# Memory scan: bfloat16 parts read by stride out of float32 tiles, the history written by ScalarE, the first output term in half the matmuls

## The edit

The new function `top` views the upper 16 bits of each float32 of a tile as a bfloat16 with a step of two, that is of four bytes from one number to the next; it is the number truncated, not rounded. Tiles `h_now`, `dy_now`, `coef_y` and `coef_h` become float32 and hold the full number, its remainder after truncation, and the remainder of that. PE reads all three by `top`. The instructions that only made a bfloat16 copy, or a float32 one beside it, go, and so do the tiles `coef`, `coef_rest`, `now_rest` and `dy_pad`.

`silu` writes h into `h_now` alone. ACT copies it into the history after each sigmoid and counts that in the new semaphore `h_stored`, for which POOL's `prod`, DVE's `silu` and `gradient_chunk`, and the work between chunks wait. POOL's `prod`, `hg` and `hs` read the present h from `h_now`, where its 32 numbers stand side by side.

`b0_f` loses its half of zeros: the two output halves stand side by side in one 128-wide weight, so 16 columns (two blocks of sequences) go through one matmul, and `first_y` takes 12 matmuls of 16 columns where it took 24 of 8. DVE reads of the result the half that belongs.

```diff
+def top(x):
+    x = x.bitcast(BF16)
+    return x[(*(slice(None) for _ in x.shape[:-1]), slice(1, None, 2))]
...
-        b0_f, b0_t = bf("b0_f", [128, 3, 2, 2, 128]), bf("b0_t", [128, 3, FH])
-        h_now, dy_now = bf("h_now", [128, 2, 3, 4 * QB]), bf("dy_now", [128, 2, 3, 2 * QB])
+        b0_f, b0_t = bf("b0_f", [128, 3, 2, 2, DM]), bf("b0_t", [128, 3, FH])
+        h_now, dy_now = sb("h_now", [128, 2, 3, 4 * QB]), sb("dy_now", [128, 2, 3, 2 * QB])
...
                             pool.wait_ge(h_ready, 2 * t + g + 1)
-                            now = hist_h[:, c % 2, :, :, i:i + 1].rearrange("p a (c b) s -> p a c b s", c=2)[:, :, :, QB * g:QB * (g + 1), :]
+                            pool.wait_ge(h_stored, 2 * t if i else 2 * t + g + 1)
+                            now = h_now[:, g, 0, :].rearrange("p (a c b) -> p a c b", a=2, c=2).unsqueeze(4)
...
-                            h = h_at(hist_h, g, c, i)
-                            P.tensor_tensor(quads(hg[:, g, :]), h, quads(sg[:, g, :]), ALU.mult)
-                            P.tensor_tensor(quads(hs[:, g, :]), h, quads(sg[:, g, :]), ALU.add).then_inc(pool_step, 1)
+                            P.tensor_tensor(hg[:, g, :], h_now[:, g, 0, :], sg[:, g, :], ALU.mult)
+                            P.tensor_tensor(hs[:, g, :], h_now[:, g, 0, :], sg[:, g, :], ALU.add).then_inc(pool_step, 1)
...
                                 A(sg[:, g, :], z[:, g, :], ACT.Sigmoid).then_inc(sg_ready, 1)
+                                act.wait_ge(h_ready, 2 * (c * NC + 2 * i + k) + g + 1)
+                                A(h_at(hist_h, g, c, 2 * i + k), quads(h_now[:, g, 0, :]), ACT.Copy).then_inc(h_stored, 1)
...
-                            for n, (a, b2, (w, m)) in enumerate((a, b2, p) for a in range(2) for b2 in range(2) for p in PAIRS):
-                                mm = MM(first_y(g), b0_f[:, w, a, b2, :], now(a, b2, m), start=n == 0, stop=n == 23)
+                            for n, (a, (w, m)) in enumerate((a, p) for a in range(2) for p in PAIRS):
+                                mm = MM(first_y(g), b0_f[:, w, a, :, :].rearrange("p c m -> p (c m)"), top(h_now[:, g, m, 2 * a * QB:2 * (a + 1) * QB]), start=n == 0, stop=n == 11)
...
-                        hi, mid, lo = (parts[:, g, w, 0:c, :] for w in range(3))
-                        full, rest = coef[:, g, 0:c, :], coef_rest[:, g, 0:c, :]
-                        V.tensor_tensor(hi, score(g)[:, 0:c, :], wm[:, k, g, 0:c, :], ALU.mult)
+                        full, rest, lo = (parts[:, g, w, 0:c, :] for w in range(3))
                         s.mark(V.tensor_tensor(full, score(g)[:, 0:c, :], wm[:, k, g, 0:c, :], ALU.mult))
                         beside[0]()
                         dve.wait_ge(step, s.base + s.n)
-                        V.tensor_tensor(mid, full, hi, ALU.subtract)
-                        s.mark(V.tensor_tensor(rest, full, hi, ALU.subtract))
+                        s.mark(V.tensor_tensor(rest, full, top(full), ALU.subtract))
                         beside[1]()
                         dve.wait_ge(step, s.base + s.n)
-                        V.tensor_tensor(lo, rest, mid, ALU.subtract).then_inc(coef_ready, 1)
+                        V.tensor_tensor(lo, rest, top(rest), ALU.subtract).then_inc(coef_ready, 1)
...
-                        V.tensor_tensor(h_at(hist_h, g, c, i), quads(z[:, g, :]), quads(sg[:, g, :]), ALU.mult).then_inc(h_ready, 1)
-                        hi, mid, lo = (h_now[:, g, w, :] for w in range(3))
-                        V.tensor_tensor(hi, z[:, g, :], sg[:, g, :], ALU.mult).then_inc(step, 1)
...
+                        full, rest, lo = (h_now[:, g, w, :] for w in range(3))
+                        if t >= 1:
+                            dve.wait_ge(h_stored, 2 * t + g - 1)
+                        V.tensor_tensor(full, z[:, g, :], sg[:, g, :], ALU.mult).then_inc(h_ready, 1)
                         dve.wait_ge(h_ready, 2 * t + g + 1)
-                        V.tensor_tensor(quads(mid), h_at(hist_h, g, c, i), quads(hi), ALU.subtract)
-                        s.link(V.tensor_tensor(quads(now_rest[:, g, :]), h_at(hist_h, g, c, i), quads(hi), ALU.subtract))
-                        V.tensor_tensor(lo, now_rest[:, g, :], mid, ALU.subtract).then_inc(parts_ready, 1)
+                        s.link(V.tensor_tensor(rest, full, top(full), ALU.subtract))
+                        V.tensor_tensor(lo, rest, top(rest), ALU.subtract).then_inc(parts_ready, 1)
...
-                            V.scalar_tensor_tensor(dy_pad[h, g, b2, :], ysum[h, g, :], 2.0 / DM, rest[h, g, :], ALU.mult, ALU.add)
                             V.scalar_tensor_tensor(dy_now[h, g, 0, b2 * QB:(b2 + 1) * QB], ysum[h, g, :], 2.0 / DM, rest[h, g, :], ALU.mult, ALU.add)
...
-                        V.tensor_tensor(dy_now[:, g, 1, :], full, dy_now[:, g, 0, :], ALU.subtract)
-                        s.mark(V.tensor_tensor(now_rest[:, g, 0:2 * QB], full, dy_now[:, g, 0, :], ALU.subtract))
+                        s.mark(V.tensor_tensor(dy_now[:, g, 1, :], dy_now[:, g, 0, :], top(dy_now[:, g, 0, :]), ALU.subtract))
...
+                        dve.wait_ge(h_stored, 2 * t if t > c * NC else 2 * t + g + 1)
```

More of the change, by code:

```diff
@@ L1381, in memory_scan @@
         own = sb("own", [128, QB])
-        coef, coef_rest = sb("coef", [128, 2, NCH - 1, 2 * QB]), sb("coef_rest", [128, 2, NCH - 1, 2 * QB])
-        coef_y, coef_h = bf("coef_y", [128, 2, 3, NCH - 1, 2 * QB]), bf("coef_h", [128, 2, 3, NCH - 1, 2 * QB])
+        coef_y, coef_h = sb("coef_y", [128, 2, 3, NCH - 1, 2 * QB]), sb("coef_h", [128, 2, 3, NCH - 1, 2 * QB])
         room = H_room[:, :, :].rearrange("p b d -> p (b d)")
@@ L1399, in memory_scan @@
         score_y = lambda g: ps[:, g, 128:128 + (NCH - 1) * 2 * QB].rearrange("p (c j) -> p c j", c=NCH - 1)
-        first_y = lambda g: ps[:, g, 256:256 + QB]
+        first_y = lambda g: ps[:, g, 256:256 + 2 * QB]
         first_h = lambda g: ps[:, g, 320:320 + 4 * QB]
@@ L1423, in memory_scan @@
         summed, zprod_ready, dz_ready, pool_step, wm_ready = sem("summed"), sem("zprod_ready"), sem("dz_ready"), sem("pool_step"), sem("wm_ready")
-        turned, h_kept, dz_kept, base_done, base_added, g_masked = (sem(n) for n in ("turned", "h_kept", "dz_kept", "base_done", "base_added", "g_masked"))
+        turned, h_stored, dz_kept, base_done, base_added, g_masked = (sem(n) for n in ("turned", "h_stored", "dz_kept", "base_done", "base_added", "g_masked"))
         def split_work(c):
@@ L1529, in _ @@
                         n = 4 * (c - 1)
-                        act.wait_ge(h_ready, 2 * c * NC)
+                        act.wait_ge(h_stored, 2 * c * NC)
                         for j, (src, parts, rest) in enumerate(split_work(c)):
@@ L1551, in _ @@
                 act.wait_ge(dz_ready, 2 * NT)
+                act.wait_ge(h_stored, 2 * NT)
                 dump(NCH - 1)
@@ L1562, in _ @@
                         pe.wait_ge(dz_ready, 2 * c * NC)
+                        pe.wait_ge(h_stored, 2 * c * NC)
                         for n, x in ((2, hist_dz), (0, hist_h)):
@@ L1588, in forward_scores @@
                         def forward_scores(g):
-                            now = lambda a, b2, m: h_now[:, g, m, (2 * a + b2) * QB:(2 * a + b2 + 1) * QB]
+                            now = lambda a, b2, m: top(h_now[:, g, m, (2 * a + b2) * QB:(2 * a + b2 + 1) * QB])
                             pe.wait_ge(parts_ready, 4 * t + g + 1)
@@ L1609, in forward_past @@
                                 for n, (cc, (w, m)) in enumerate((cc, p) for cc in range(c) for p in PAIRS):
-                                    mm = MM(past_y(g), dy_t[:, cc, w, g, :], coef_y[:, g, m, cc, :], start=n == 0, stop=n == 6 * c - 1)
+                                    mm = MM(past_y(g), dy_t[:, cc, w, g, :], top(coef_y[:, g, m, cc, :]), start=n == 0, stop=n == 6 * c - 1)
                                 mm.then_inc(past_y_done, 1)
@@ L1635, in backward_past @@
                                                 mm = MM(past_h3(g)[:, 2 * a + b2, 0:3 - w, :], h_t[:, cc, w, 2 * b2 + g, a * 128:(a + 1) * 128],
-                                                        coef_h[:, g, 0:3 - w, cc, b2 * QB:(b2 + 1) * QB], start=cc + w == 0, stop=True, skip_group_check=True)
+                                                        top(coef_h[:, g, 0:3 - w, cc, b2 * QB:(b2 + 1) * QB]), start=cc + w == 0, stop=True, skip_group_check=True)
                                 mm.then_inc(past_h_done, 1)
@@ L1661, in _ @@
                 s = Steps(dve, step)
-                for parts, x, left in ((lambda w: b0_f[:, w, :, :, :].rearrange("p a c m -> p (a c m)"), M["b0"][:, :, :, :].rearrange("p a c m -> p (a c m)"), room[:, 1280:1792]),
+                for parts, x, left in ((lambda w: b0_f[:, w, :, :, :], bc(M["b0"][:, :, 0:1, 0:DM], 128, 2, 2, DM), room[:, 1280:1536].rearrange("p (a c m) -> p a c m", a=2, c=2)),
```

(1 more changed line is left out.)

27 lines of the change are left out of this document (11 added, 16 removed).

## The program it belongs to

```python
def _mlp(params, z):
    W0, W1, P0, P1 = params
    h = jax.nn.silu(z @ W0 + z @ P0)
    return h @ W1 + h @ P1
...
def step(carry, xs):
    cp, cm = carry                       # parameters and momenta
    k_t, v_t, q_t, a_t, th_t, e_t = xs
    g = jax.vmap(jax.grad(loss_fn))(cp, k_t, v_t)   # mean((mlp(k) - v) ** 2)
    nm = m * e_t - th_t * g              # for each of the four arrays
    np_ = p * (1.0 - a_t) + nm
    out_t = jax.vmap(_mlp)(np_, q_t)
    return (np_, nm), out_t
```

## The kernel as it stood

| | before |
|---|---|
| median of 3 runs | 4805.38 us (4797.8 to 4815.11) |
| the profiled execution's own time | 4832.4 us |
| its span | 4830.5 us |
| granted TensorE clock, mean | 0.748 of full speed |
| PE busy | 4060.1 us, 84% |
| DVE busy | 2715.6 us, 56% |
| POOL busy | 657.0 us, 14% |
| ACT busy | 500.8 us, 10% |

### One profiled run, no edit

One profiled execution on the slowest core, in us unless ns is written; L12 is line 12 of the kernel. 1 busy time (PEld: TensorE's weight loads), 2 busy tenths in 40 slices (PEclk: granted clock), 3 DMA queues, 4 the chain that ended last, 5 costly groups with the idle time before them and its releaser, 6 DMA issues. The chain is left out here.

```text
span 4830.5 us, 123138 instructions
## 1 busy us (share of the span) xinstructions
PE 4060.1 (84%) x50796; PEld 3447.1 (71%) x50796; DVE 2715.6 (56%) x9674; ACT 500.8 (10%) x981; POOL 657.0 (14%) x1709
## 2 busy tenths in 40 slices
PE   7999999999999997876575767879889879987687
PEld 5888887778888975444255666778888879876544
DVE  4544444154444532237568888887887776771412
ACT  0101001301001022112110000000000000001111
POOL 1000000000000000000023232231222221222121
PEclk9999999999999998777555555555555555556678
DMA  1000000000000000000030100000000000003111
GB/s 34 15 15 2 15 15 2 2 14 6 15 1 15 1 2 9 15 4 0 19 81 26 32 24 29 23 23 27 23 26 20 17 26 17 20 16 91 24 35 27
DMA packets 189743, 97.03 MB, mean 20 GB/s; under 512 B 139462, under 2 KB 172534, under 8 KB 188631
## 3 DMA queue, kind: packets, MB, share of 16 engines
q1 hardware_dynamic: 183574, 84.19, 7.4%
q10 hardware_dynamic: 4626, 7.39, 0.4%
...
q0 software_dynamic: 1280, 2.10, 0.2%
...
## 5 line engine op out<-in xcount | busy, mean ns | idle before, releaser
L1603 PE MATMUL sc_ps<-H,sc_cols 128*128 128x128 f32 x1536 | 394.3, 438 | 0.0
L1594 PE MATMUL sc_ps<-sc_h_now,sc_h_f 128*128 128x8 bf16 x11520 | 332.0, 168 | 73.7 <-DVE sc_h_now L1718 73.2
L1594 PEld LDWEIGHTS sc_ps<-sc_h_now,sc_h_f 128*128 128x128 bf16 x11520 | 319.9, 104 | 80.9 <-DVE sc_h_now L1718 80.0
L340 PEld LDWEIGHTS im_acc<-im_cwt,im_chan 128*128 128x128 f32 x2048 | 268.7, 191 | 123.0 <-issue 123.0
L427 DVE COPY im_chan<-im_ring 128x512 f32<-128x512 f32 x256 | 173.5, 688 | 306.6 <-PE im_ring L296 306.6
L1603 PEld LDWEIGHTS sc_ps<-H,sc_cols 128*128 128x128 f32 x1536 | 342.3, 328 | 0.0
L448 ACT ACTIVATE im_a<-im_acc 128x512 f32<-128x512 f32 x256 | 152.8, 597 | 1440.7 <-PE im_acc L340 1440.7
L338 PE MATMUL im_acc<-im_u,im_e 97*128 97x512 f32 x512 | 265.3, 599 | 37.4 <-DVE im_chan L427 37.4
L340 PE MATMUL im_acc<-im_cwt,im_chan 128*128 x2048 | 270.1, 274 | 0.0
...
L423 DVE COPY im_u<-im_ring 80x512 f32<-80x512 f32 x256 | 176.0, 687 | 144.8 <-PE im_ring L290 144.8
L257 PE MATMUL im_ring<-im_d,im_a 128*128 128x128 f32 (+1 forms) x2048 | 239.9, 280 | 16.9 <-issue 8.3
...
## 6 DMA issues: line engine op xcount, KB each, us to landing
...
sc_w_row<-mem_w_rows_dram SPq DMA_DIRECT2D x192, 64.0 KB, 2.5
...
```

The lines of the kernel that those rows point to most:

```text
L340: mm = MM(acc[:, p % 2, m:512:4], chan[:, p % 2, m * 128:(m + 1) * 128], cwt[:, bass.ds(l, 1), :].rearrange("p a c -> p (a c)"), start=Fal ...
L1594: MM(score_h(g)[:, cc, b2 * QB:(b2 + 1) * QB], h_f[:, cc, w, a, (2 * b2 + g) * GW:(2 * b2 + g + 1) * GW], now(a, b2, m), start=n == 0, sto ...
L1603: mm = MM(hh(g), cols[:, b2, :], prod[:, g, a, b2 * GW:(b2 + 1) * GW], start=a + b2 == 0, stop=a + b2 == 2)
```

## On the chip

Faster: a run takes 4.3% less time than it did.

The changed kernel takes 4596.94 us (median of 4 runs, 4592.61 to 4608.69), the kernel before 4810.24 us beside it; the ratio is 0.9565, 95% interval 0.9541 to 0.9589. That is 209 us off the time, 198 to 221 by the interval; the prediction had 193.

A forecast was written before the change was run, and what follows sets the result against it. DVE was taken to set the pace in chunks 0 and 1, PE and DVE's hand-over from chunk 3. Savings of 13.0 us times 16 gave 208, less 15 for lost races, 193: median 4805.4 to 4612 us, range 4555 to 4690.

The forecast's parts named there:

- The first coefficients: Chunks 2 to 5: DVE's last part ready at about 3458.8, not 3460.95, so PE's matmuls begin 2.05 us earlier.
- the retiming: One step of chunk 3 worked through anew: DVE's remainders get ahead of POOL's products, PE's coefficient matmuls begin 2.05 us earlier.
- The cap by PE's floor: A step can't shorten by more than PE's idle time: at most 2.4 us in chunk 3, 2.7 in chunk 5.
- the chain: Chunks 2 to 5: 2.05 us at the coefficients and the rest of the step's loop, together 3.1 us a step.
- The floor: PE's busy time a step after the change: 17.2 us in chunk 3, 20.5 in chunk 5.
- The ten: DVE instructions dropped from a step in chunk 0, at 0.09 us each: 0.9 us a step.
- the 18: DVE instructions dropped from a step after chunk 0, at 0.10 us each: 1.8 us a step in chunk 1.
- The race charged back: DVE's remainders losing to POOL's `z_prod` in a quarter of 64 steps of chunks 2 to 5, 0.95 us each: 15 us.
- The clock: PE's clock, granted at 0.52 to 0.53 throughout, stays there; the sum has no term for it.
- The first output term: PE's 12 matmuls take 0.48 us: 0.30 us saved for each group, 0.6 a step, if PE is on the path.
- The work taken as hidden: ACT's 192 copies (44 us on an idle engine), PE's strided reads and POOL's shorter strides, the last two taken as 0.
- The bound of 10 us: Most that PE's strided reads could cost: 10,368 matmuls of 16 columns in the scan, 29 ns each against 27.9.

The follow-up runs named there:

- APART: Changed kernel with matmuls of coefficients with stored h taking several parts at once already in chunk 3: 4594.39 us (0.9541); in chunk 2 as well: 4606.08 us (0.9556).
- h alone: The kernel before with only h in float32, read by stride, and ACT's copy into the history: 4709.07 us, ratio 0.9792.

## Looking back

### Why the prediction was right

*The first coefficients.* Right in the mechanism and close in time: the retiming put the last part 1.95 us after the start of silu, and it ends after 1.82; PE's matmuls were put at 2.10 and start at 2.14. Holding `z_prod` back on the kernel before, and putting it earlier in the changed one, show the cause from both sides. But the step I retimed was one with a long wait, 1.77 us; 97.9 us over 80 steps is 1.2. The cap by PE's floor kept that from inflating the sum in chunks 3 and 5. The 2.7 us of chunks 2 and 4 was a midpoint between the chain and the cap, and that both measured 2.7 is luck.

*The floor.* 17.2 us a step in chunk 3, measured 17.2 (275.15 / 16); 20.5 in chunk 5, measured 20.9. The floor was right, though PE is not alone at it, as APART showed.

*The terms.* For chunks 0 to 5: 0.9, 1.8, 2.7, 2.4, 2.7 and 2.5 us a step predicted; 1.2, 2.3, 2.7, 2.5, 2.7 and 2.3 measured. "The ten give 0.9 us a step in chunk 0" and "the 18 give 1.8 in chunk 1" were mis-sized: I counted silu's instructions at their issue spacing, though L1716's collision with `prod`, named one paragraph earlier, exists there too. h alone shortened chunk 0 by 10.7 us and chunk 1 by 21.0, 0.7 and 1.3 us a step for four instructions counted at 0.4; in chunk 1 the coefficients collide as well (L1704 took 351 ns on average there). The two terms were 13 us too small; with the race below that is most of the way from 193 us to the 219 of the profiled chunks.

*The race charged back.* 15 us for a quarter of the steps was too much in chunks 2 to 4 and about right in chunk 5 only, where it takes 0.2 of the 2.5.

*The clock.* The sum has no term for it because "a shorter step makes PE no denser than that". That was wrong: PE is busy for 98% of chunk 3 and 97% of chunk 5, where it was 91% before. The granted clock stayed at 0.52 all the same, so the wrong premise cost nothing.

*The first output term.* 0.6 us a step when PE has the pace, as worked out: 0.60 in chunk 3. Worth 40 us on top of the rest, by the ratio.

*The work taken as hidden.* ACT's copies take 257 ns each, more than the 229 assumed, and cost nothing. The strided reads by PE cost nothing: 176 ns where the contiguous ones took 175, and 0.47 us for twelve matmuls of the first output term where 0.48 was worked out. The bound of 10 us for them was too low by its own figures, since 16 columns at 1.84 ns are 29.5 ns, 1.6 more than 27.9, or 16 us; nothing hung on it. POOL's `hg` takes 251 ns from side-by-side numbers where it took 261, so the 171 that the prediction worked out from the Trainium skill (GPSIMD Engine Reference, section 7) is not seen here; that section is about kernels written for GpSimd's own cores.
